# Attention on one core: the weighing matmuls wait for every four blocks of split probabilities in place of the whole pair

**Trace summary.** One profiled execution on the slowest core, in us unless ns is written; L12 is line 12 of the kernel. 1 busy time (PEld: TensorE's weight loads), 2 busy tenths in 40 slices (PEclk: granted clock), 3 DMA queues, 4 the chain that ended last, 5 costly groups with the idle time before them and its releaser, 6 DMA issues. The chain is left out here.

```text
span 2178.5 us, 41238 instructions
## 1 busy us (share of the span) xinstructions
PE 2044.0 (94%) x13409; PEld 1808.9 (83%) x13409; DVE 1675.8 (77%) x3503; ACT 1361.8 (63%) x2735; POOL 814.9 (37%) x792
## 2 busy tenths in 40 slices
PE   8999989999999999999999999899959999999990
PEld 6888878988888988899888898677748999999980
DVE  5899987877678776787767876577757888888874
ACT  3677776766667656676666766322327777877761
POOL 1000023332233322332323332133335777787760
PEclk9999999999999999999999999999969999999995
DMA  7558563010520105201062000767637999999987
GB/s 243 184 216 286 215 217 123 34 59 21 183 104 26 59 22 189 98 25 63 18 238 87 25 26 20 264 239 275 232 102 217 296 297 299 303 293 296 298 220 245
DMA packets 140170, 362.60 MB, mean 166 GB/s; under 512 B 16209, under 2 KB 33233, under 8 KB 135377
## 3 DMA queue, kind: packets, MB, share of 16 engines
q1 hardware_dynamic: 111312, 292.09, 37.7%
q0 software_dynamic: 28672, 68.17, 13.2%
HBM read 224.27 MB, written 135.94 MB: 165 GB/s over the span
## 5 line engine op out<-in xcount | busy, mean ns | idle before, releaser
L653 PE MATMUL p_S<-p_kT,p_q 128*128 128x512 f32 (+3 forms) x1920 | 473.6, 377 | 10.6 <-ACT p_prob L729 9.9
L653 PEld LDWEIGHTS p_S<-p_kT,p_q 128*128 128x128 f32 x1920 | 324.2, 190 | 59.0 <-ACT p_prob L729 15.3
L840 POOL TENSOR_SCALAR p_prob<-p_prob,p_inv 128x128 f32<-128x128 f32 (+7 forms) x256 | 191.3, 747 | 457.1 <-DVE p_inv L789 457.1
L840 POOL TENSOR_SCALAR p_prob<-p_prob,p_inv,p_part 128x1024 f32<-128x1024 f32 x128 | 153.0, 1196 | 496.0 <-DVE p_inv L794 496.0
L665 PE MATMUL p_TP<-p_ident,p_prob 128*128 128x128 f32 x2176 | 304.4, 274 | 1.8 <-DVE p_pT1l L800 1.8
L778 DVE TENSOR_REDUCE p_nmax<-p_S 128x1 f32<-128x1024 f32 (+7 forms) x256 | 251.7, 983 | 23.0 <-PE p_S L653 22.0
L665 PEld LDWEIGHTS p_TP<-p_ident,p_prob 128*128 128x128 f32 x2176 | 246.2, 141 | 25.9 <-DVE p_pT1l L800 5.6
L738 ACT CAST p_pT1h<-p_TP 128x512 fp32r<-128x512 f32 (+3 forms) x320 | 154.7, 526 | 152.9 <-PE p_TP L665 152.7
L738 ACT CAST p_pT0h<-p_TP 128x512 fp32r<-128x512 f32 (+3 forms) x320 | 155.2, 526 | 151.9 <-PE p_TP L665 150.6
L686 PE MATMUL p_O<-p_pT0h,p_v 128*128 128x256 f32 x1088 | 227.5, 293 | 6.0 <-DVE p_pT0l L800 6.0
L686 PE MATMUL p_O<-p_pT1h,p_v 128*128 128x256 f32 x1088 | 226.7, 293 | 6.2 <-issue 3.8
(11 more groups left out here) (221 smaller groups left out, 4507.4 us busy)
## 6 DMA issues: line engine op xcount, KB each, us to landing
p_w_raw<-in_gu SPq DMA_DIRECT2D x64, 768.0 KB, 6.9
qk_scratch<-p_qout SPq DMA_DIRECT2D x80, 512.0 KB, 2.7
p_q<-qk_scratch SPq DMA_DIRECT2D x16, 2048.0 KB, 9.2
o_scratch<-p_oT SPq DMA_DIRECT2D x128, 256.0 KB, 2.3
p_ot<-o_scratch SPq DMA_DIRECT2D x32, 1024.0 KB, 7.0
p_w_raw<-in_gu SPq DMA_DIRECT2D x64, 256.0 KB, 8.3
v_scratch<-p_vout SPq DMA_DIRECT2D x16, 512.0 KB, 3.2
p_t_raw<-in_dn SPq DMA_DIRECT2D x32, 256.0 KB, 7.9
```

The source lines that it names most:

```text
L653: mm = nc.tensor.matmul(out, x, y, start=(n == 0), stop=(n == 2))
L840: nc.gpsimd.tensor_scalar(prob[k][:, cols], prob[k][:, cols], inv[:, k:k + 1], scale, ALU.mult, ALU.mult).then_inc(normed, 1)
```

**Old kernel.**

| quantity | before |
|---|---|
| time, median of 3 runs | 2180.68 us (2179.51 to 2182.07) |
| time of the profiled execution | 2180.33 us |
| span of the profiled execution | 2178.5 us |
| PE matmul busy | 2044.0 us (94% of the span) |
| PE weight load busy | 1808.9 us (83%) |
| DVE busy | 1675.8 us (77%) |
| ACT busy | 1361.8 us (63%) |
| POOL busy | 814.9 us (37%) |

**Computes.**

```python
q = (x @ Wq + bq).reshape(B, T, H, HD)      # T = 2048, H = 16, HD = 128
k = (x @ Wk + bk).reshape(B, T, HKV, HD)    # HKV = 4
v = (x @ Wv + bv).reshape(B, T, HKV, HD)
q, k = _rope(q, cos, sin), _rope(k, cos, sin)
...
scores = jnp.einsum('bgjtd,bjsd->bgjts', q, k) * scale
scores = jnp.where(mask[None, None, None], scores, -jnp.inf)   # causal
wei = jax.nn.softmax(scores, axis=-1)
out = jnp.einsum('bgjts,bjsd->bgjtd', wei, v)
...
x = _layernorm(x + attention(x))
x = _layernorm(x + ffn(x))
```

**Patch.** Before, the first part of a pair's weighing waits once until all transposed groups of both units of the pair are split. After, that wait is gone, and each run of key blocks waits at its first block and at every block whose number is a multiple of four, until the group of four that holds the block has been split for the pair's second unit (its first unit's groups come earlier in the same count). The second part and the halves, which had no wait on the split of their own, get such waits as well. Order and number of all matmuls, transposes and copies stay.

```diff
@@ -678,9 +678,11 @@
                     elif p % 8 == 0:
                         pe.wait_ge(v_in[p // 8], j * 16 + 16)
-                    pe.wait_ge(turn_lo, j * TG[U] + (TG[2 * p + 2] + FREE - back * TG[U]))
                     pe.wait_ge(o_lo, j * PAIRS + (p + 1 - back * PAIRS))
-                for s in range(mid, hi) if half == 1 else range(lo, mid):
+                blocks = range(mid, hi) if half == 1 else range(lo, mid)
+                for s in blocks:
+                    if s == blocks[0] or s % 4 == 0:
+                        pe.wait_ge(turn_lo, j * TG[U] + (TG[2 * p + 1] + s // 4 + 1 + FREE - back * TG[U]))
                     for n, (x, y) in enumerate(split3([v[:, s, h, :] for h in (HI, LO)],
                                                       [pT[p % 2][h][:, s, :, :] for h in (HI, LO)])):
                         mm = nc.tensor.matmul(O[p % 2][:], x, y, start=(s == 0 and n == 0),
```

**Effect.** Change in run time: -0.34%.

| | before | after |
|---|---|---|
| time, median of 8 runs each | 2181.19 us | 2173.78 us (2171.91 to 2175.57) |
| ratio after/before | | 0.9966, 95% interval 0.9955 to 0.9977 |
| span of the profiled execution | 2178.5 us | 2171.2 us |
| first mask matmul (L655) to last weighing matmul of the attention, from the trace | 1084.09 us | 1076.23 us |

The attention became 7.86 us shorter, the span 7.3 us. Behind the attention the change won nothing: from the last weighing to the first matmul of the output projection it is 8.71 us before and 8.69 us after.

What follows compares the result with a forecast made beforehand. PE was taken to bound the attention, running almost without a gap in fixed order. From 2180.68 us, 8.4 us of stops came off, giving 2172.3 us; 0.6 us allowed for reappearing stops gave 2172.9 us, range 2170.8 to 2176.8 us.

Steps and rivals of the forecast that it cites:

- Where the stops are, and that the wanted blocks are ready: Attention, eight places at heads' widest units: first wanted blocks split by 546.67 us, before PE is free, so PE continues at once.
- That satisfied waits are free: Weighing in the attention: 280 more waits, 102 per head in place of 32, seem to cost nothing when already satisfied.
- The rival of an estimated 0.05 us for each wait: Waits between weighing matmuls hold up weight loads: 14 us added over 280 waits, 2186.3 us; chance of slower 0.05.
- The four transposes that the prediction sets beside eight: PE's transposes: eight with a wait between groups take 1.03 us, four take 0.60 us, 0.11 us per further transpose either way.
- The sum of the stops, 8.4 us from the idle column: PE's eight waits for the split where heads' widest units finish: 6.0 + 2.4 = 8.4 us, if all comes back.
- The allowance of 0.6 us for stops that come back: Attention: 0.6 us of the gain allowed for stops that reappear at the next exponential or buffer.

**Why the prediction was right in sum, and which of its terms were not.**

- **The main cause.** The kernel became faster by 7.4 us (2181.19 to 2173.78 us, ratio 0.9966, 0.9955 to 0.9977) because TensorE (PE) no longer stops eight times, twice at each of three seams between heads and twice in the tail, the end of the last head. It waited there for the split (the step of VectorE, DVE, that makes the low part of the transposed probabilities) of the widest units' last groups of four key blocks, of which the next weighing doesn't need a block yet. With the tail's two stops alone removed that stretch got 3.66 us shorter (26.88 to 23.22 us) and the kernel took 2178.44 us, against 2181.01 us before in the same rounds; with the seams' six alone it took 2176.67 us.
- **Where the stops are, and that the wanted blocks are ready: right.** The prediction read that the first two groups of the unit were split before TensorE was free, so that it would go on at once, and that the transposes behind would just find their buffers. After the change the weighing at the first seam starts 1.01 us after the start of the eight transposes, in place of 2.74 us, and the next transposes follow without a stop.
- **That satisfied waits are free: right.** By the code the change adds 284 waits; the prediction counted 280, one too few per head. Over units 20 to 63 of the first head (a unit is 128 query rows), which hold none of the eight stops and 57 of the added waits, the trace shows 213.89 us before and 213.87 us after. The rival of an estimated 0.05 us for each wait rests on no row, and at that price this stretch would be 2.9 us longer. The four transposes that the prediction sets beside eight (0.60 and 1.03 us) are the last four of a run of eight that began at 899.35 us, cut by the edge of the view; four that stand alone, from 317.17 us, take 0.60 us too, so the comparison holds.
- **The sum of the stops, 8.4 us from the idle column: too small.** It is 10.43 us, 6.79 at the seams and 3.64 in the tail. Matmuls that follow one another overlap in the timeline: at the first seam after the change the weighing starts 0.24 us before the transposes' drawn end (546.81 + 1.25 = 548.06 against 547.82 us). A stop ends that overlap too, so each costs its idle time and about 0.25 us, and eight times 0.25 is the 2 us that were missing. The Trainium skill, "Perfetto Trace Analysis", section "Tensor Engine Instruction (MATMUL, LD_WEIGHTS)", states that a matmul's reported end is estimated and not observed; the start 0.24 us ahead of a drawn end agrees.
- **The allowance of 0.6 us for stops that come back: too small.** 2.78 us came back, all that the third seam had won (2.28 us) and some more. The prediction expected such stops "at the next exponential or buffer", with no row for their size, and looked at no store; that ScalarE moves up with TensorE held at two of the three seams. At the third a faster seam brings ScalarE (ACT) sooner to a copy into an output buffer; the store of that buffer's old content stands in the queue behind 3 MB of weights, 0.5 MB of keys and 2 MB of queries and landed 9.7 us after its issue, where the median of such stores around it is 2.6 us. The copy came 1.63 us late, and with it the exponentials and TensorE's next scores. Counted from the last head's first mask matmul, the store also landed later than before, 24.4 us on in place of 23.8; whether that makes the 0.5 us that came back beyond the gain is not shown. With the weights' load moved away the same stretch took 7.03 us in place of 9.81 us, as in the kernel before, and the kernel 2172.06 us; with the load moved and the old wait kept, it took 2181.54 us, no change. The Trainium skill, "DMA: Bandwidth & Descriptors", section "Queues, rings and completion order", states that each DMA engine consumes the descriptors of a ring in order; the store's landing 0.7 us after the queries ahead of it, 9.7 us after its issue, agrees.
- **The sum.** Predicted were 8.4 - 0.6 = 7.8 us; the trace has 10.43 - 2.78 = 7.65 us, and 0.2 us more from stretches that vary by themselves. That the time came out so near was luck: two terms were too small by 2.0 and 2.2 us with opposite signs.
- **What varies by itself.** The first head's units 5 to 20 took 25.18 us before and 25.64 after, but also 25.77 us in the kernel with the old wait and the load moved. In four of the six traces ScalarE waits there 0.44 to 0.89 us for the store of an output tile, with the old waits too. The turns of the loop took 9.07 to 9.93 us in six traces without any order by kernel. No cause is claimed for these.

**What to carry to other kernels.**

Where an engine in fixed order waits for a whole set and then begins with its first members, wait member by member; that removes stops only where the last members come late, here at the ends of the heads. Price a stop of TensorE not by the idle column alone but by the distance of starts, with a like place without the stop beside it. Before such a gain is counted, look which transfers were issued at a time that doesn't move with it: a store that landed 1.2 us ahead of the copy that needs its buffer came too late once the seam took 2.3 us less. The weights' load was issued 5.2 us after the last head's first mask matmul in both kernels.

**What the runs showed of the hardware that was not expected.**

A large load queued just ahead delays what stands behind it by most of its own length: the 2 MB of queries landed after 16.9 us with the 3 MB of weights, which took 10.5 us, issued 1.7 us ahead of them, and after 9.0 us without; the 256 KB store behind both took 9.7 us, and 3.9 us without the weights. And an engine that a profile names as releaser need not be the cause: at the turn of the loop TensorE stood 1.84 us with no wait and 1.88 us with one whose groups had been split eight microseconds before.
